# Down weights of a mixture of experts fetched from HBM by register address, with row halves by step parity

**Trace summary.** How to read it: one execution, slowest core, us unless ns; L and a number is a source line. 1 busy time by engine, 2 the same in 40 slices (tenths; PEclk the granted TensorE clock), 3 DMA queues, 4 the chain that set the end, 5 groups by cost and what they waited for, 6 DMA issues and landing times.

```text
span 362.3 us, 8648 instructions
## 1 busy us (share of the span) xinstructions
PE 335.4 (93%) x2710; PEld 249.3 (69%) x2711; DVE 250.7 (69%) x721; ACT 181.2 (50%) x343; POOL 252.0 (70%) x506
## 2 busy tenths in 40 slices
PE   6888779898999989999999999999999999999982
PEld 3776546565765655589999999999975456655572
DVE  4888598889999997556456545444486386668686
ACT  2685478796788786454555545555452101110100
POOL 6567388887778877425666667777884777777773
PEclk9999899999999999999999999999999999999998
DMA  8960244544595566689998854687975334443443
GB/s 245 235 153 3 74 129 152 176 148 151 164 246 165 170 215 194 183 239 254 358 298 253 257 190 161 188 251 251 321 248 186 101 116 130 131 132 116 130 145 115
DMA packets 73036, 66.81 MB, mean 184 GB/s; under 512 B 9053, under 2 KB 68701, under 8 KB 72993
## 3 DMA queue, kind: packets, MB, share of 16 engines
q1 hardware_dynamic: 66433, 49.30, 45.5%
q0 software_dynamic: 6144, 16.79, 14.8%
q10 hardware_dynamic: 416, 0.18, 0.3%
HBM read 36.78 MB, written 29.23 MB: 182 GB/s over the span
## 4 chain that ended last, share of the span: by engine, by line
PE 64%; DVE 19%; issue 6%; ACT 4%; POOL 3%; DMA 3%; SPq 0%; DVEq 0%; POOLq 0%
PE bank L665 17%; PE bank L604 15%; PE bank L690 10%; PE bank L624 7%; PE bank L639 5%; POOL xs_d L1517 3%; PE bank L418 3%; DVE xall L1102 3%; DVE xall L1096 2%; DVE xall L1339 2%; DMA xs_d<-spare,slot_i 1%; PE bank L487 1%; DMA wall<-in_x 1%; ACT xall L852 1%; PE bank L545 1%
## 5 line engine op out<-in xcount | busy, mean ns | idle before, releaser
L1517 POOL DMA_INDIRECT xs_d<-spare,slot_i x64 | 63.9, 999 | 24.9 <-issue 7.0
L1609 POOL DMA_INDIRECT wall<-y_d,y_row x64 | 62.5, 977 | 24.3 <-issue 18.9
L665 PE MATMUL bank<-xall,spare 128*128 x508 | 63.8, 278 | 0.0
L1293 DVE TENSOR_TENSOR spare<-bank,spare 64x512 f32<-64x512 f32 (+1 forms) x64 | 44.1, 690 | 28.1 <-ACT spare L910 27.3
L1544 POOL COPY spare<-wall 128x256 f32 x127 | 50.0, 415 | 17.6 <-PE bank L665 9.3
L665 PEld LDWEIGHTS bank<-xall,spare 128*128 128x128 f32 x508 | 59.4, 192 | 2.1
L604 PE MATMUL bank<-xnT,xall 128*128 128x512 f32 x128 | 57.3, 594 | 0.0
L923 ACT ACTIVATE spare<-bank 128x512 f32<-128x512 f32 (+1 forms) x62 | 33.6, 593 | 28.2 <-PE bank L690 16.5
L861 ACT ACTIVATE xall<-bank 98x1024 bf16<-98x1024 bf16 x32 | 32.9, 1027 | 19.4 <-PE bank L437 19.4
L604 PEld LDWEIGHTS bank<-xnT,xall 128*128 128x128 f32 x128 | 24.1, 190 | 25.2 <-issue 24.4
L886 ACT ACTIVATE xall<-bank 128x512 f32<-128x512 f32 x16 | 9.5, 597 | 59.6 <-PE bank L604 59.6
(11 more groups left out here) (174 smaller groups left out, 630.4 us busy)
## 6 DMA issues: line engine op xcount, KB each, us to landing
y_d<-spare SPq DMA_DIRECT2D x31, 512.0 KB, 4.1
wall<-in_wg SPq DMA_DIRECT2D x16, 256.0 KB, 3.5
wall<-in_wu SPq DMA_DIRECT2D x16, 256.0 KB, 4.3
wdn<-in_wd SPq DMA_DIRECT2D x16, 256.0 KB, 4.5
spare<-xs_d SPq DMA_DIRECT2D x32, 128.0 KB, 2.9
small<-xs_d SPq DMA_DIRECT2D x32, 128.0 KB, 3.1
wall<-in_x SPq DMA_DIRECT2D x4, 512.0 KB, 5.6
base_d<-spare SPq DMA_DIRECT2D x16, 128.0 KB
```

Source lines behind the costliest of these rows:

```text
L665: ins = pe.matmul(up_bank_of(G)[:, j * P:(j + 1) * P], wcur[i % NW][:, c * 2 * F:(c + 1) * 2 * F], x_half[c][:, bass.ds(o, P)], start=c == ...
L1293: ins = dve.tensor_tensor(hT[G % 2][half, 0:n], up_bank_of(G)[F:P, 0:n], sg[0:F, 0:n], ALU.mult)
L1517: pool.indirect_dma_start(out=xs_d, out_offset=bass.IndirectOffsetOnAxis(ap=slot_i[:, T, k:k + 1], axis=0), in_=x_n[b][:, t, :], in_offset ...
L1609: pool.indirect_dma_start(out=yk[:, T, k, :], out_offset=None, in_=of, in_offset=bass.IndirectOffsetOnAxis(ap=y_row[:, T, k:k + 1], axis=0 ...
```

**Timings so far.**

- median of 3 runs: 364.33 us (364.06 to 364.92)
- the profiled execution: 363.56 us, span 362.3 us
- mean granted TensorE clock: 0.991
- TensorE matmuls busy: 335.4 us (93%)
- TensorE weight loads busy: 249.3 us (69%)
- VectorE busy: 250.7 us (69%)
- ScalarE busy: 181.2 us (50%)
- GpSimd busy: 252.0 us (70%)
- HBM read, written: 36.78 MB, 29.23 MB

**Task.**

```python
xn = _layernorm(x)
x = x + attention(xn) + ffn(xn)          # attention: 16 heads of 16, one k/v head, window 64

# ffn: n = 2048 tokens, E = 64 experts, F = 64, K = 4 experts for each token
logits = flat @ router_w
scores = softmax(logits)
_, topk_idx = top_k(logits + router_bias, K)
topk_scores = take_along_axis(scores, topk_idx); topk_scores /= topk_scores.sum(-1)
comb = zeros((n, E)).at[arange(n)[:, None], topk_idx].set(topk_scores)
g = silu(einsum('nd,edf->nef', flat, wg))
u = einsum('nd,edf->nef', flat, wu)
routed = einsum('ne,nef,efd->nd', comb, g * u, wd)      # wd: 64 x 64 x 256
shared = two dense experts of 256 hidden features        # silu(x swg) * (x swu), then swd
```

**Change tried.** The down weights are no longer loaded whole to SBUF, and GpSimd no longer copies them. For each step SyncE issues one transfer of 64 x 256 floats (64 KB) from HBM, at the row that a register holds, into a ring of 8 pairs; an even step lies in partitions 0 to 63 and an odd one in 64 to 127. The activations of a step are written once, to the row half of its parity, and its down product is one matmul of 256 columns from that half. Even steps' products go to one bank, odd ones' to the other. The first three groups' transfers are issued around the end of the attention stage, those of group G + 2 between the stores of the results of groups G - 2 and G - 1.

```diff
@@ layout
-    dcur = [used_up.take(P), rg.take(P)] + [cb[...].bitcast(f32) for i in range(2)]
-    OTHER_DOWN = NT * TOPK // GS + 1
-    dcur_late = [x[:, h * P:(h + 1) * P] for x in xrow[0:2] for h in range(2)]
-    down_weights_of = lambda G: dcur_late if G >= OTHER_DOWN and (G - OTHER_DOWN) % 2 == 0 else dcur
+    NPAIR = 8
+    ring = wdn[:, NT * E:NT * E + NPAIR * D].rearrange("p (i d) -> p i d", d=D)
+    wd_rows = wd.rearrange("e f d -> (e f) d")
+    pairs_of = lambda G: range(G * GS // 2, -(-in_group(G).stop // 2))
+    pair_loaded = lambda q: (s[f"wd{q % NPAIR}"], (q // NPAIR * 2 + min(2, NBLK - 2 * q)) * 16)
@@ tensor: down(G)
-            pe.wait_ge(s["down_weights"], in_group(G).stop)
+            for q in pairs_of(G):
+                sem, n = pair_loaded(q)
+                pe.wait_ge(sem, n)
             for i in in_group(G):
-                j = i % GS
-                for half, o in enumerate(y_banks(G)):
-                    rows64 = slice(half * F, (half + 1) * F)
-                    ins = pe.matmul(o[:, j * P:(j + 1) * P], hT[G % 2][rows64, j * P:(j + 1) * P],
-                                    down_weights_of(G)[j][rows64, :], start=True, stop=True)
-                    if i == in_group(G).stop - 1:
-                        ins.then_inc(s["down"], 1)
+                j, odd = i % GS // 2, i % 2
+                half = slice(odd * F, (odd + 1) * F)
+                ins = pe.matmul(y_banks(G)[odd][:, j * D:(j + 1) * D], hT[G % 2][half, j * P:(j + 1) * P],
+                                ring[half, i // 2 % NPAIR, :], start=True, stop=True)
+                if i + 2 >= in_group(G).stop:
+                    ins.then_inc(s["down"], 1)
@@ scalar: copy_y(G)
-            for half, o in enumerate(y_banks(G)[0:2 if G < NGRP - 2 else 1]):
-                act.activation(yb[G % 2][:, 0:n, half * P:(half + 1) * P], o[:, 0:n * P]..., ACT.Copy)
+            for odd, o in enumerate(y_banks(G)[0:2 if G < NGRP - 2 else 1]):
+                act.activation(yb[G % 2][:, odd:n:2, :], o[:, 0:(n + 1 - odd) // 2 * D]..., ACT.Copy)
@@ vector: hidden(G)
-            for half in (slice(0, F), slice(F, P)):
-                ins = dve.tensor_tensor(hT[G % 2][half, 0:n], up_bank_of(G)[F:P, 0:n], sg[0:F, 0:n], ALU.mult)
+            by_pair = lambda v: v.rearrange("p (j o t) -> p j o t", o=2, t=P)
+            for odd in range(2):
+                m = (n // P + 1 - odd) // 2
+                ins = dve.tensor_tensor(hT[G % 2][odd * F:(odd + 1) * F, 0:m * P].rearrange("p (j t) -> p j t", t=P),
+                                        by_pair(up_bank_of(G)[F:P, :])[:, 0:m, odd, :],
+                                        by_pair(sg[0:F, :])[:, 0:m, odd, :], ALU.mult)
@@ gpsimd
-        def pick_down(G):
-            ...
-            for i in in_group(G):
-                if i < E and i % EG == 0:
-                    pool.wait_ge(s[f"wdn{i // EG}"], LOADS["wdn"])
-                o = pool.snap(down_reg[G % 2][i % GS], min_val=0, max_val=(E - 1) * P)
-                pool.tensor_copy(down_weights_of(G)[i % GS], wdn[:, bass.ds(o, P)]).then_inc(s["down_weights"], 1)
@@ sync
-        def load_down(groups):
-            for j in groups:
-                es = slice(j * EG, (j + 1) * EG)
-                ...
-                for h in range(2):
-                    sp.dma_start(wdn_v[h * F:(h + 1) * F, es],
-                                 wd[es, :, h * P:(h + 1) * P].rearrange("e f d -> f e d")).then_inc(s[f"wdn{j}"], 16)
-                    yield
+        def load_down(G):
+            sp.load(row_reg[G % 2][0:len(in_group(G))], wslice[0:1, 1, G * GS:in_group(G).stop])
+            for i in in_group(G):
+                q, odd = divmod(i, 2)
+                if odd == 0 and q >= NPAIR:
+                    sp.wait_ge(s["down"], 2 * ((q - NPAIR) * 2 // GS + 1))
+                o = sp.snap(row_reg[G % 2][i % GS], min_val=0, max_val=(E - 1) * F)
+                sp.dma_start(ring[odd * F:(odd + 1) * F, q % NPAIR, :],
+                             wd_rows[bass.ds(o, F), :]).then_inc(s[f"wd{q % NPAIR}"], 16)
@@ sync: the loads of all down weights during the attention stage go; after it
+        load_down(0)
         load_blocks(NX, 10)
         store_base(NT - 3)
         load_blocks(10, 14)
         store_base(NT - 2)
-        loads = load_down(range(E // EG - 2, E // EG))
-        for b in (14, 16):
-            next(loads)
-            next(loads)
-            load_blocks(b, b + 2)
+        load_blocks(14, 16)
+        load_down(1)
+        load_blocks(16, 18)
+        load_down(2)
@@ sync: in the loop over groups, behind store_y(G - 2) and the block loads of group G
+            if G + 2 < NGRP:
+                load_down(G + 2)
```

More of the change, by code:

```diff
@@ L108 @@
     "x0 x1 x2 x3 edges picks c32 router wproj c16 bias scattered wsh wshd wo v1_0 v1_1 v1_2 v1_3 placed0 placed1 bo base_stored0 base_stored1 "
-    "w0 w1 w2 w3 w4 w5 w6 w7 wdn0 wdn1 wdn2 wdn3 wdn4 wdn5 wdn6 wdn7 acc0 acc1 acc2 acc3 xrow0 xrow1 xrow2 xrow3 xrow4 xrow5 xrow6 xrow7 y0 y1 out "
+    "w0 w1 w2 w3 w4 w5 w6 w7 wd0 wd1 wd2 wd3 wd4 wd5 wd6 wd7 acc0 acc1 acc2 acc3 xrow0 xrow1 xrow2 xrow3 xrow4 xrow5 xrow6 xrow7 y0 y1 out "
     "x_T kvr proj q_T k_T by_query max_T by_key weighted o_T a_T shared projected g_T up down "
@@ L117 @@
     "q_left diag wslice shifted gate k_out k_near o_out max mpart max_out rden a_tok ah hs h y_out_dve gT_dve expert_read with_x with_bo based sum "
-    "v_fill fill prep roped k_split weights down_weights "
+    "v_fill fill prep roped k_split weights "
 ).split() + [f"fetched{T}" for T in range(NT - 1)] + [f"last_fetched{k}" for k in range(TOPK)]
@@ L258, in build @@
     xrow = [rg.take(D) for _ in range(NX // 2)] + [used_up.take(D) for _ in range(NX // 2)]
-    dcur = [used_up.take(P), rg.take(P)] + [cb[:, 2 * i * P:2 * (i + 1) * P].bitcast(f32) for i in range(2)]
-    OTHER_DOWN = NT * TOPK // GS + 1
     bo_late = xrow[2]
-    dcur_late = [x[:, h * P:(h + 1) * P] for x in xrow[0:2] for h in range(2)]
-    down_weights_of = lambda G: dcur_late if G >= OTHER_DOWN and (G - OTHER_DOWN) % 2 == 0 else dcur
+    rg.take(P)
     sg = rg.take(GS * P)
@@ L277, in build @@
     wall_v = wall[:, :].rearrange("p (e n) -> p e n", n=WE)
-    wdn_v = wdn[:, :].rearrange("p (e d) -> p e d", d=P)
+    NPAIR = 8
+    ring = wdn[:, NT * E:NT * E + NPAIR * D].rearrange("p (i d) -> p i d", d=D)
+    wd_rows = wd.rearrange("e f d -> (e f) d")
     GN = GT * P
@@ L298, in build @@
     PER_T = QB * 2
-    LOADS = {"wproj": 3 * 16, "wsh": 2 * S * 16, "wo": 4 * 16, "w": 2 * NC * 16, "wdn": 2 * 16}
+    LOADS = {"wproj": 3 * 16, "wsh": 2 * S * 16, "wo": 4 * 16, "w": 2 * NC * 16}
     XT = lambda T: (T + 1) * PER_T
@@ L686, in down @@
             for i in in_group(G):
-                j = i % GS
-                for half, o in enumerate(y_banks(G)):
-                    rows64 = slice(half * F, (half + 1) * F)
-                    ins = pe.matmul(o[:, j * P:(j + 1) * P], hT[G % 2][rows64, j * P:(j + 1) * P],
-                                    down_weights_of(G)[j][rows64, :],
-                                    start=True, stop=True)
-                    if i == in_group(G).stop - 1:
-                        ins.then_inc(s["down"], 1)
+                j, odd = i % GS // 2, i % 2
[4 more added lines that the diff above has]
+                    ins.then_inc(s["down"], 1)
         busy()
@@ L920, in copy_y @@
                 act.wait_ge(s[f"y{G % 2}"], G // 2 * 16)
-            for half, o in enumerate(y_banks(G)[0:2 if G < NGRP - 2 else 1]):
-                act.activation(yb[G % 2][:, 0:n, half * P:(half + 1) * P], o[:, 0:n * P].rearrange("p (j d) -> p j d", d=P),
+            for odd, o in enumerate(y_banks(G)[0:2 if G < NGRP - 2 else 1]):
+                act.activation(yb[G % 2][:, odd:n:2, :], o[:, 0:(n + 1 - odd) // 2 * D].rearrange("p (j d) -> p j d", d=D),
                                ACT.Copy).then_inc(s["y_out"], 1)
@@ L1281, in routing @@
             yield
-            chain(dve.tensor_scalar(wslice[0:1, 1, :], erow[0:1, :], float(P), None, ALU.mult))
+            chain(dve.tensor_scalar(wslice[0:1, 1, :], erow[0:1, :], float(F), None, ALU.mult))
             chain(dve.scalar_tensor_tensor(diag[0:1, :], erow[0:1, :], -1.0, k16["ramp"][0:1, :], ALU.mult, ALU.add))
@@ L1291, in hidden @@
                 dve.wait_ge(s["down"], 2 * (G - 1))
-            for half in (slice(0, F), slice(F, P)):
-                ins = dve.tensor_tensor(hT[G % 2][half, 0:n], up_bank_of(G)[F:P, 0:n], sg[0:F, 0:n], ALU.mult)
+            by_pair = lambda v: v.rearrange("p (j o t) -> p j o t", o=2, t=P)
+            for odd in range(2):
+                m = (n // P + 1 - odd) // 2
+                ins = dve.tensor_tensor(hT[G % 2][odd * F:(odd + 1) * F, 0:m * P].rearrange("p (j t) -> p j t", t=P),
+                                        by_pair(up_bank_of(G)[F:P, :])[:, 0:m, odd, :], by_pair(sg[0:F, :])[:, 0:m, odd, :],
+                                        ALU.mult)
```

(31 more changed lines are left out.)

**Estimate beforehand.** TensorE was taken to bound the stage of 32 groups, with the down stage on its path. Minus 5 us there, plus 1 to 2 for transfers, made about 3.5 us less: 361 us, range 354 to 367.

**After the run.** Run time went up by 14.7%.

The changed kernel takes 417.81 us (median of 10 runs, 416.31 to 420.26) for 364.68 us of the kernel before beside it (363.19 to 365.43): 1.147 times as long, 95% interval 1.144 to 1.150. One thing in the description of the kernel has to be put right for what follows: there are 64 blocks of token rows and 127 steps, each step one block with one expert. So the blocks are loaded and transposed in the first half of the groups only; behind about 210 us before, and 242 us after, no block load is issued.

The account below looks back on a forecast made before the run.

Parts of the forecast that it names:

- the price of the transfers: Stage of 32 groups: about 85 GB/s more fits at 210 to 240 us, overloads 240 to 260; plus 1 to 2 us.
- The wait of ScalarE for the y stores: At 240 to 260 us: transfer share about 1.14, so stores of y would hold ScalarE and the banks.
- The term for TensorE: Down stage: eight 256-column records overlapping in pairs take 0.86 to 0.96 us for 1.09, saving 4 to 7 us over 32 groups.
- the two row halves overlap: Down stage: records of the two halves already overlap; 256-column ones, if overlapping in pairs, take 4 to 4.5 times 214 ns.
- the guess that the loads paced the old form: Down stage before: weight loads probably pace the 128-column records at 68 ns each; the change halves the loads.
- TensorE was the limit of the stage before: Groups' stage, about 180 to 280 us: TensorE is the limit, busy 30.00 of 30 us at 210 to 240 us.
- VectorE and GpSimd had slack: Groups' stage, 210 to 260 us: dropping GpSimd's 127 copies and halving VectorE's products doesn't shorten the path by itself.
- The rival named: Down stage: 256-column records don't overlap across halves, 1.71 us, 0.62 us more a group, about 384 us; slower overall 0.22.

**Why the prediction was wrong.**

It forecast 361 us, between 354 and 367; the kernel takes 417.8 us for 364.7 us before.

**Main cause.** SyncE's queue became the limit of the stage of 32 groups. The change replaces 16 large loads, made earlier, by 127 transfers that share one in-order queue with the block loads and the y stores (the transfers of each group's results to HBM). An issue costs SyncE about 0.6 us whether it brings 64 KB or 4 KB, and each group's registers another 0.5 us. A group needs 6.11 us of the queue while blocks are loaded, for 4.05 of TensorE's work before, and 3.63 us or more after, for 3.08. The y stores come late, ScalarE waits 85.8 us for their buffers (10.0 before), and TensorE waits behind it and for late blocks and down weights. With one fixed transfer of 256 KB a group in place of four of 64 KB, the same bytes took 368.5 us. With the four made sixteen times smaller the kernel took 419.8 us. With the four unchanged but issued by GpSimd it took 376.1 us. So it is the number of issues on that queue, not the bytes or the memory, and the addresses only as far as SyncE has to read them.

**Where the 53 us lie.** In the profiles the first y store is issued 8.3 us later (176.5 for 168.2 us), and the 31 intervals to the last store grow by 44.6 us (152.6 for 108.0 us); that is 52.9 us, and the spans differ by 54.0. The late start comes from the issues for the first four groups: it is there (176.9 us) when only those are made, and gone (167.4 us) when GpSimd makes them. Of the 44.6 us, 26.3 lie in the first 11 intervals, with block loads, and 18.4 in the other 20. With the addresses fixed in the program, so that no register is read, the kernel took 402.0 us, about 16 us less; with the four merged into one besides, 368.5 us, 33.5 us less again. With each group's store issued ahead of the four transfers it took 407.6 us, about 10 us less; that share overlaps with the others and isn't to be added. TensorE's granted clock was 0.85 between 210 and 240 us, where it had been idle between groups; with one transfer a group it was 1.00 from 200 to 240 us and TensorE never idle. So the lower clock came with the idle time. TensorE's busy time grew by 20.0 us (355.4 for 335.4), most of it by the clock (it was 336.1 with one transfer a group); but some of that may have passed while the queue was the limit anyway, and what the clock added to the time wasn't separated.

**The step that failed** is the price of the transfers. The prediction put them at plus 1 to 2 us in its sum, by bytes and by the busy share of the DMA engines alone: 85 GB/s more, up to 3 us too much at 240 to 260 us. The transfers behind the first four groups cost 49 us: without them the kernel took 368.8 us. The prediction had no term for the engine that issues them, since SyncE has no column of busy time. The trace of before gave the warning, though not the size: a group's five issues filled 2.1 of 4.05 us, at 0.36 to 0.43 us each, so that nine would fill about 3.8 by estimate. In the full queue each took longer, the older five 3.0 us and the four new ones 2.5, with 0.5 for the registers. The wait of ScalarE for the y stores was foreseen, but as an effect of traffic, and traffic didn't cause it. The Trainium skill, Perfetto Trace Analysis, section "What "DMA-bound" means", names this case among those of a DMA-bound kernel, an issuing engine's track that is "solid DMA slices"; the trace of the changed kernel agrees, with nine issues in 6.11 us and one gap of 0.52 us. The bytes, which were the worry, cost little: at 293 GB/s and a share of 0.91, with one transfer a group, TensorE was busy all the time from 200 to 240 us.

**The term for TensorE was mis-sized.** It was to save 0.13 to 0.23 us a group, 4 to 7 us in all. The eight 256-column records take 1.06 us from start to start, the sixteen of 128 columns took 1.09: 0.03 us a group, 1 us over 32 groups. That the two row halves overlap was right: one after the other, at 214 ns each, the eight would need 1.71 us. Halving the number of weight loads gave nothing worth having, so the guess that the loads paced the old form isn't borne out by the gain.

**What was right.** TensorE was the limit of the stage before, and VectorE and GpSimd had slack, so that their lighter work brought nothing: with the ring filled once, no transfers after, and all other parts of the change in place the kernel took 368.8 us, 1.2% more than before. That remainder lies at 170 to 180 us, where sixteen issues for the first four groups still stand between the block loads: TensorE waits 2.8 us, and its granted clock is 0.75 there and 0.95 from 180 to 200 us, which is worth another 3.5 us by estimate (a quarter of 10 us and a twentieth of 20).

**The rival named** in the prediction, serial 256-column records with 384 us, was the wrong one. A slower kernel had a chance of 0.22, but not for the reason that came; the time came from a place that neither side of the prediction had looked at.

**Open.** Why an issue takes 0.58 us in a full queue and 0.36 us in one with gaps (the y store's), and why four to fixed addresses took 2.39 us and later 2.89, wasn't separated. Nor is it shown what holds the eight down records to 1.06 us where perfect overlap would give 0.86, or how the 4 us that one transfer a group still costs divide between traffic and issues.

**What to carry to other kernels.**

Count the issues that each queue has in a period of the pipeline, take their time from the issuing engine's timeline with the gaps between them, and compare the sum with the period, before asking about bytes. Take it with a margin, as the issues got longer when the queue filled. Replacing a few large early loads by many small late ones turns a cost that was hidden into one for each step on an in-order queue, and delays what stands behind them, here the stores that free a buffer. If the addresses must be single, give the issues to an engine with slack: GpSimd, relieved of its copies, gave back 42 of the 53 us. The Trainium skill, DMA: Bandwidth & Descriptors, section "Issuing engines are not separate DMA queues", says that issuing from more engines saves only issue time, usually small beside the transfer. One issue was small here too, 0.62 us beside 2.2 us to landing; nine for each group weren't, and moving four of them to GpSimd was worth the 42 us.

**What the runs showed of the hardware.**

- An issue on SyncE's queue costs the same for 64 pieces of 64 bytes and 64 pieces of 1 KB (2.46 us for four in both), and 0.51 us for one of 256 pieces of 1 KB. In these runs the number of transfers sets it, not that of pieces or bytes.
- A register's address costs little in the issue (0.62 us for 0.60 us); reading four registers from SBUF costs 0.5 us.
- The same transfers issued by GpSimd take 0.52 us of it each, 2.25 us for four, no more than the 2.46 us that they take of SyncE; they land in 4.3 us for 2.2.
- The same y store takes 0.36 us of SyncE's queue when the queue has gaps, and 0.58 us when it is full.
- Two 64-row matmuls in different row halves overlap with 256 columns as with 128: 133 ns a record for 214 ns one after the other.
